# Constants in four transfers, more filler products and a reordered loop in an eight-core transformer kernel

## The diff under test

The change has three parts. First, the constants arrive in four transfers: `early` is cut ahead of the identity matrix (x, centre, mean and eps come first), and `late` is cut ahead of the mask (the weights and tables of the linear attention come first), with a semaphore of its own for each part; VectorE's bf16 copies of the identity and the mask move behind the linear attention. Second, fillers are added: ten ahead of unit 0's first transposes, 20 and 4 ahead of the two halves of the last unit's value products, 5 behind its variance product. Third, the loops are rotated, so that one step begins at another point of the cycle, and some calls change places within the cycle:

- TensorE: `scores_mask(n, 1)` comes ahead of `project_v(n, 0)`; `between_stacks(m, 3)`, the gates, comes ahead of the next unit's projections.
- ScalarE: `drain_qk(n, 0)` comes ahead of `mid_squares`; `between_stacks(m, 1)` comes earlier, between the last two activations of squares.
- VectorE: `weight_sums(n, 0)` comes ahead of `between_stacks` 0 and 2, and `invert_sums(n, 0)` ahead of 1 and 3; `between_stacks` 4 and 5 come earlier; `sum_squares(n, 2)` comes ahead of step 3 of the key root; `ffn_scale` comes ahead of `add_attention`.
- GpSimd: the same cyclic order, cut at another point.

```diff
--- before.py
+++ after.py
@@ -127,13 +127,15 @@
     return where, at
 
 
-EARLY, EARLY_COLS = layout([("x", T), ("centre", D), ("mean", 1), ("ident", 128), ("spread", 128), ("eps", 1)])
+
+EARLY, EARLY_COLS = layout([("x", T), ("centre", D), ("mean", 1), ("eps", 1), ("ident", 128), ("spread", 128)])
 LATE, LATE_COLS = layout([
     ("a_wq", A_H), ("a_wk", A_H), ("a_wv", A_H), ("a_wo", D), ("ones", 128), ("tri", T + 128),
     ("mask", TILES * CTX), ("turn", TILES * 4 * DH), ("scales", LAYERS * 4 * DH),
     ("ln_g", LAYERS), ("ln_b", LAYERS), ("b1", LAYERS * 2 * NCH), ("b2", LAYERS),
     ("gamma", 1), ("wgate", H), ("bgate", H),
 ])
+EARLY_PART, LATE_PART = EARLY["ident"][0], LATE["mask"][0]
 
 
 def build(nc):
@@ -259,7 +261,7 @@
         pv_var, pv_nvt, pv_spread = pv[:, 0:1], pv[:, 1:2], pv[:, 128:256]
         mm_both, pv_vars, pv_spreads = mm[:, 0:T], pv[:, 0:TILES], pv[:, 128:128 + T]
 
-        early_in, late_in = sem("early_in"), sem("late_in")
+        early_in, ident_in, late_in, rest_in = sem("early_in"), sem("ident_in"), sem("late_in"), sem("rest_in")
         qk_in = [sem("qk_in0"), sem("qk_in1")]
         vo_in = [sem("vo_in0"), sem("vo_in1")]
         ffn_in = [sem("ffn_in0"), sem("ffn_in1")]
@@ -343,8 +345,10 @@
                 wait(sp, y_done, TILES * (k - 1))
                 sp.dma_start(ffn_w[k % 2][:, :], ffn_dram[k % LAYERS]).then_inc(ffn_in[k % 2], 16)
 
-            sp.dma_start(early[:, :], early_dram).then_inc(early_in, 16)
-            sp.dma_start(late[:, :], late_dram).then_inc(late_in, 16)
+            sp.dma_start(early[:, 0:EARLY_PART], early_dram[:, 0:EARLY_PART]).then_inc(early_in, 16)
+            sp.dma_start(early[:, EARLY_PART:], early_dram[:, EARLY_PART:]).then_inc(ident_in, 16)
+            sp.dma_start(late[:, 0:LATE_PART], late_dram[:, 0:LATE_PART]).then_inc(late_in, 16)
+            sp.dma_start(late[:, LATE_PART:], late_dram[:, LATE_PART:]).then_inc(rest_in, 16)
             for layer in range(A_LAYERS):
                 load_attn(layer)
                 if layer != B_LAYER:
@@ -445,6 +449,8 @@
             @for_units(ALL_UNITS)
             def transpose_qk(n, j):
                 if is_ffn(n):
+                    if n == 0 and j == 0:
+                        keep_busy(10)
                     pe.wait_ge(rot_done, 4 * ffn_unit(n) + j + 1)
                 else:
                     pe.wait_ge(b_taken, 4 * (n - B_UNITS[0]) + j + 1)
@@ -486,6 +492,8 @@
             @for_units(ALL_UNITS)
             def values(m, b):
                 t = m % TILES
+                if m == UNITS - 1:
+                    keep_busy((20, 4)[b])
                 pe.wait_ge(v_set, 2 * (m + 1))
                 pe.wait_ge(own_placed, 2 * m + b + 1)
                 pe.wait_ge(before_placed, 2 * m + b + 1)
@@ -578,6 +586,7 @@
                 last.then_inc(both_vars, 1)
                 keep_busy(5)
                 pe.wait_ge(both_steps, BOTH_STEPS * (k + 1))
+                pe.wait_ge(ident_in, 16)
                 for t in range(TILES):
                     last = pe.matmul(tile(pv_spreads, t), both_rstd[:, t:t + 1].to_broadcast([128, 128]), spreader,
                                      start=True, stop=True, skip_group_check=True)
@@ -602,6 +611,8 @@
             @for_units(FFN_UNITS)
             def mid_var(m):
                 norm_var(("ffn", m))
+                if m == UNITS - 1:
+                    keep_busy(5)
 
             @for_units(FFN_UNITS)
             def mid_spread(m):
@@ -630,34 +641,34 @@
                         keep_busy((5, 2)[i - 1])
 
             for step in STEPS:
+                project_qk(step - 2, 1)
+                project_qk(step - 2, 2)
+                values(step - 3, 0)
+                project_qk(step - 2, 3)
+                values(step - 3, 1)
+                out_proj(step - 3, 0)
+                out_proj(step - 3, 1)
+                transpose_qk(step - 2, 0)
+                transpose_qk(step - 2, 1)
+                mid_centre(step - 3)
+                scores_mask(step - 2, 1)
+                project_v(step - 2, 0)
+                mid_var(step - 3)
+                scores_mask(step - 2, 0)
+                transpose_qk(step - 2, 2)
+                project_v(step - 2, 1)
+                mid_spread(step - 3)
+                scores(step - 2, 0)
+                ffn_hidden(step - 3, 1)
+                transpose_qk(step - 2, 3)
+                ffn_hidden(step - 3, 0)
+                scores(step - 2, 1)
+                ffn_out(step - 3)
+                between_stacks(step - 3, 0)
+                between_stacks(step - 3, 1)
                 between_stacks(step - 3, 2)
+                between_stacks(step - 3, 3)
                 project_qk(step - 1, 0)
-                project_qk(step - 1, 1)
-                project_qk(step - 1, 2)
-                values(step - 2, 0)
-                project_qk(step - 1, 3)
-                between_stacks(step - 3, 3)
-                values(step - 2, 1)
-                out_proj(step - 2, 0)
-                out_proj(step - 2, 1)
-                transpose_qk(step - 1, 0)
-                transpose_qk(step - 1, 1)
-                mid_centre(step - 2)
-                project_v(step - 1, 0)
-                mid_var(step - 2)
-                scores_mask(step - 1, 0)
-                scores_mask(step - 1, 1)
-                transpose_qk(step - 1, 2)
-                project_v(step - 1, 1)
-                mid_spread(step - 2)
-                scores(step - 1, 0)
-                ffn_hidden(step - 2, 1)
-                transpose_qk(step - 1, 3)
-                ffn_hidden(step - 2, 0)
-                scores(step - 1, 1)
-                ffn_out(step - 2)
-                between_stacks(step - 2, 0)
-                between_stacks(step - 2, 1)
 
         @block.scalar
         def _(act):
@@ -799,34 +810,34 @@
                     square_centred(("n2", m))
 
             for step in STEPS:
+                gelu(step - 3, 1)
+                gelu(step - 3, 2)
+                exps(step - 2, 0)
+                set_next(step - 3)
+                between_stacks(step - 3, 0)
+                exps(step - 2, 1)
+                take_v(step - 2, 1)
+                take_qk(step - 1, 0)
+                take_squares(step - 1, 0)
+                place_before(step - 2, 0)
+                take_squares(step - 1, 1)
+                take_qk(step - 1, 1)
+                place_before(step - 2, 1)
+                take_squares(step - 1, 2)
+                outputs(step - 2, 0)
+                between_stacks(step - 3, 1)
+                take_squares(step - 1, 3)
+                take_qk(step - 1, 2)
+                outputs(step - 2, 1)
                 take_qk(step - 1, 3)
                 set_mid(step - 2)
-                between_stacks(step - 3, 1)
+                drain_qk(step - 1, 0)
                 mid_squares(step - 2)
-                drain_qk(step - 1, 0)
                 drain_qk(step - 1, 1)
                 drain_qk(step - 1, 2)
                 take_v(step - 1, 0)
                 gelu(step - 2, 0)
                 drain_qk(step - 1, 3)
-                gelu(step - 2, 1)
-                gelu(step - 2, 2)
-                exps(step - 1, 0)
-                set_next(step - 2)
-                between_stacks(step - 2, 0)
-                exps(step - 1, 1)
-                take_v(step - 1, 1)
-                take_qk(step, 0)
-                take_squares(step, 0)
-                place_before(step - 1, 0)
-                take_qk(step, 1)
-                take_squares(step, 1)
-                place_before(step - 1, 1)
-                take_squares(step, 2)
-                outputs(step - 1, 0)
-                take_squares(step, 3)
-                take_qk(step, 2)
-                outputs(step - 1, 1)
 
         @block.vector
         def _(dve):
@@ -1093,9 +1104,11 @@
             both_roots(0)
             dve.tensor_tensor(a_in[:, :], both_cen[:, :], pv_spreads, ALU.mult).then_inc(a_in_set, TILES)
             dve.wait_ge(late_in, 16)
+            linear_attention()
+            dve.wait_ge(ident_in, 16)
             dve.tensor_copy(identb[:, :], ident).then_inc(halved, 1)
+            dve.wait_ge(rest_in, 16)
             dve.tensor_copy(maskb[:, :, :], mask.rearrange("p (t c) -> p t c", t=TILES)).then_inc(halved, 1)
-            linear_attention()
             dve.wait_ge(a_ymul, 2)
             dve.wait_ge(zeroed, 5)
             both_roots(1)
@@ -1132,20 +1145,32 @@
                         norm_scale_shifted(("n2", m), m % TILES)
 
             for step in STEPS:
+                ffn_gated(step - 2, 0)
+                ffn_gated(step - 2, 1)
+                ffn_gated(step - 2, 2)
+                scores_max(step - 1, 1)
+                scores_less_max(step - 1, 1)
+                weight_sums(step - 1, 0)
+                between_stacks(step - 2, 0)
+                between_stacks(step - 2, 2)
                 invert_sums(step - 1, 0)
+                between_stacks(step - 2, 1)
```

(31 more changed lines are left out.)

## The computation

```python
x = x + attn_a(layernorm(x))          # linear attention, elu(x)+1 features, H = 64
x = x + stack(layernorm(x))           # six layers, weights shared by both stacks
x = x + attn_b(layernorm(x))          # RMS norm, 16 heads of 64, window 32, gates
x = x + stack(layernorm(x))

def stack(x):
    for i in range(6):
        x = attn_layer(shift_tokens(x), Wqkv[i], q_scale[i], k_scale[i], Wo[i]) + x
        x = ffn_layer(shift_tokens(x), g[i], bln[i], W1[i], b1[i], W2[i], b2[i]) + x
    return x

def attn_layer(x, Wqkv, qs, ks, Wo):  # 16 heads of 64, window 32: each window sees itself and the one before
    q, k, v = split(x @ Wqkv)
    q, k = l2norm(q) * qs, l2norm(k) * ks
    q, k = rotate(q), rotate(k)       # rotary tables with a scale that grows along the sequence
    return local_softmax_attention(q, k, v) @ Wo

def ffn_layer(x, g, b, W1, b1, W2, b2):
    xn = (x - mean) / sqrt(var + 1e-5) * g + b
    a, gate = split(xn @ W1 + b1)     # 341 each
    return a * gelu(gate) @ W2 + b2
```

## Where the time went without the edit

| | us |
|---|---|
| median of 3 runs | 622.98 |
| lowest and highest | 621.2 to 623.11 |
| the profiled execution | 624.64 |
| its span on the slowest core | 622.8 |
| spans of the eight cores | 618.1 to 622.8 |
| TensorE busy in the span | 536.3 (86%) |
| VectorE busy | 477.6 (77%) |
| ScalarE busy | 433.8 (70%) |
| GpSimd busy | 368.8 (59%) |

### Profiler output for the unedited kernel

One profiled execution on the slowest core, in us unless ns is written; L12 is line 12 of the kernel. 1 busy time (PEld: TensorE's weight loads), 2 busy tenths in 40 slices (PEclk: granted clock), 3 DMA queues, 4 the chain that ended last, 5 costly groups with the idle time before them and its releaser, 6 DMA issues.

```text
span 622.8 us, 14390 instructions; the slowest of 8 cores (618.1 to 622.8 us)
## 1 busy us (share of the span) xinstructions
PE 536.3 (86%) x5083; PEld 354.7 (57%) x5083; DVE 477.6 (77%) x1262; ACT 433.8 (70%) x850; POOL 368.8 (59%) x471
## 2 busy tenths in 40 slices
PE   6877898899889988988977888998898899889955
PEld 3424575566556655754744645755565567557554
DVE  2468889888888888896245798888889888888842
ACT  1135877977787788776755659778877877797762
POOL 6256577558656955773131765595578558655930
PEclk8878999999999999999999999999999999999968
DMA  8600123022032220210301320230321212100000
GB/s 242 221 2 19 51 69 103 2 99 74 2 104 68 68 67 39 70 68 2 105 10 58 106 68 2 69 104 1 104 70 37 75 63 69 36 2 3 1 7 4
DMA packets 6119, 36.78 MB, mean 59 GB/s; under 512 B 672, under 2 KB 928, under 8 KB 2592
## 3 DMA queue, kind: packets, MB, share of 16 engines
q1 hardware_dynamic: 6048, 35.86, 17.6%
HBM read 35.73 MB, written 0.13 MB: 58 GB/s over the span
## 4 chain that ended last, share of the span: by engine, by line
PE 45%; ACT 15%; POOL 14%; DVE 14%; issue 9%; DMA 2%; POOLq 0%; ACTq 0%; DVEq 0%; SPq 0%
PE tp L454 7%; PE pj L441 6%; POOL dense L1224 6%; PE sc L480 5%; ACT L725 5%; PE pj L428 5%; PE mm L533 4%; ACT pr L725 4%; POOL rot L1237 4%; PE mm L547 3%; DVE sums L1009 3%; DVE turned L986 3%; PE pv L510 3%; POOL rot L1246 3%; DVE prT L1031 2%
## 5 line engine op out<-in xcount | busy, mean ns | idle before, releaser
L1211 POOL TENSOR_TENSOR pr<-pr,rs 128x512 f32<-128x512 f32 x52 | 54.0, 1042 | 190.2 <-DVE rs L1023 190.2
L428 PE MATMUL pj<-attn_w,x_in 128*128 128x512 f32 x192 | 108.6, 654 | 48.0 <-DVE turned L986 25.9
L1237 POOL TENSOR_TENSOR rot<-turned 128x512 f32<-128x512 f32 x96 | 121.1, 1271 | 18.9 <-DVE turned L986 15.9
L986 DVE TENSOR_TENSOR turned<-pj,tabs 128x1024 f32<-128x1024 f32 x96 | 116.3, 1211 | 4.8 <-ACT sq L694 3.0
L1246 POOL TENSOR_TENSOR rot<-rot,rn 128x512 f32<-128x512 f32 x96 | 99.1, 1042 | 10.7 <-DVE rn L847 7.0
L1224 POOL COPY dense<-prT 32x256 f32<-32x256 f32 x208 | 81.8, 393 | 9.6
L428 PEld LDWEIGHTS pj<-attn_w,x_in 128*128 128x128 f32 x192 | 29.5, 192 | 96.6 <-DVE turned L986 51.6
L694 ACT ACTIVATE sq<-pj 128x512 f32<-128x512 f32 x96 | 57.4, 598 | 24.9 <-PE pj L428 23.7
L737 ACT ACTIVATE dense<-prT 32x256 f32<-32x256 f32 x156 | 64.6, 414 | 7.2 <-DVE prT L1031 5.3
L454 PE MATMUL tp<-early_sb,rot 128*128 128x128 f32 x416 | 62.8, 278 | 6.5 <-POOL rot L1246 6.4
L717 ACT ACTIVATE kT<-tp 64x512 f32<-64x512 f32 x104 | 61.2, 589 | 7.4 <-PE tp L454 6.2
(11 more groups left out here) (158 smaller groups left out, 970.5 us busy)
## 6 DMA issues: line engine op xcount, KB each, us to landing
attn_w<-attn_w SPq DMA_DIRECT2D x26, 1024.0 KB, 5.2
ffn_w<-ffn_w SPq DMA_DIRECT2D x12, 533.0 KB, 3.4
late_sb<-late SPq DMA_DIRECT2D x1, 1547.5 KB, 10.6
early_sb<-early SPq DMA_DIRECT2D x1, 321.0 KB, 3.2
out<-out_sb SPq DMA_DIRECT2D x2, 64.0 KB, 1.6
```

The costliest lines, as they stand in the source:

```text
L428: pe.matmul(pj[j % 2][:, :], x, w_qk(layer)[:, j * 512:(j + 1) * 512], start=True, stop=True).then_inc(pj_filled, 1)
L986: dve.tensor_tensor(turned[:, j, :, :].rearrange("p k (h c) -> p k h c", c=DH), by_head(pj[j % 2][:, :]).unsqueeze(1).to_broadcast([128, 2 ...
L1237: pool.tensor_tensor(dst, by_cos, by_sin[:, :, ::-1, :], ALU.add).then_inc(added, 1)
```

## On the chip

The kernel now needs 1.1% less time.

| | before | after |
|---|---|---|
| median, us | 622.32 (4 runs, 621.2 to 623.11) | 614.77 (4 runs, 614.34 to 615.93) |
| profiled execution, us | 624.64 | 615.04 |
| spans of the eight cores, us | 618.1 to 622.8 | 611.2 to 613.2 |
| TensorE busy on the slowest core, us | 536.3 | 537.0 |

The ratio of the times is 0.9885, with a 95% interval of 0.9865 to 0.9905: faster by 7.55 us between the medians. In some executions several cores ran at a lower clock and took some per cent longer, and every number here leaves those out, which leaves a single execution of one experiment, the one with fillers ahead of the wait for `late`.

The account below looks back on a forecast made before the run. Three TensorE waits, each followed by low-clock work, were taken as the bound: for `late`, unit 0's rotated keys and the last unit's placed weights. 5.7 + 1.5 + 2.8 + 2.0 = 12.0 us, taken as 11.5, gave 611.5 us, range 607 to 617.

Parts of the forecast that it names:

- The start, forecast at 5.7 us: Before unit 0: products start 3.2 us sooner without the wait for `late`; full clock and shorter fillers bring it to 5.7 us.
- the first part of `late` would land before `a_in` was ready: At the start: only the first 426 KB of `late`'s 1,547 KB gate the products, expected in before `a_in`.
- The 0.4 us from `early`'s shorter first part: At the start: `early`'s shorter first part gains about 0.4 us, so the products start near 8.6 us.
- Unit 0, forecast at 1.5 us: Wait for rotated keys: ten fillers take some 2.1 us of 3.0 us; work behind at full clock, about 1.5 us.
- The last unit and the tail, forecast at 2.8 us: At the end: fillers cover some 4.3 of a 6.4 us wait; value products 1.5 us net, hidden products 1.3 us.
- 1.5 us net: Last unit: value products halve, but the second half needs weights near 604.3 us, behind four fillers: 1.5 us net.
- The order, forecast at 2.0 us at the four units around the middle: Around the middle block: first weight sum no longer behind a norm, 0.5 us each, 2 us; ordinary units counted as nothing.
- The way to the other side that the prediction named: New order costs 0.6 us in each of 26 units, 15.6 us, time 627 us; chance of slower 0.03.

## Looking back

### Why the prediction was right on the time and wrong on its largest term

The forecast was 611.5 us with a range of 607 to 617, and the kernel took 614.77 us. The direction was right; the gain was 7.55 us where 11.5 were forecast. The time fell inside the range because the range was 10 us wide: the start and unit 0 were forecast 5.5 us too high together, and the other terms missed by less than 1 us each, partly against each other.

**The main cause.** The gain has several places, and the largest is the end of the kernel. On the median of the eight cores the whole change gave 7.0 us: 1.7 us before unit 0's output projection, 0.8 us in the twenty ordinary units, 1.1 us in the four units around the middle, 2.2 us in the last unit and 1.2 us behind it. In the last unit two parts of the change need each other. With the fillers alone TensorE waited 2.04 us behind the twenty fillers, its clock fell on five of eight cores, and the unit kept its 24.4 us on these. With the whole change the wait is 1.32 us, the clock holds on all eight cores and the unit takes 22.1 us. With the whole change and only the weight sum put back behind the output sum, the wait was 2.04 us again, the clock fell on six of eight cores, the unit took 24.4 us on these, and the ratio to the kernel before went from 0.9885 to 0.9920. Taken alone, the new order gave the ratio 0.9961, the four transfers 0.9977 and the fillers 0.9982 (an interval that reaches 1.0002): together 0.80%, where the whole change gave 1.15%. By the intervals of the four ratios that difference is 0.35% give or take 0.34%, so the times alone hardly show that the parts meet; the timelines of the last unit do.

**The start, forecast at 5.7 us: the step that failed.** The prediction took the wait for `late` (from 9.00 us to 11.83 us) and the half clock behind it from the profile's page, which is that of the slowest core (core 5), and counted both as the kernel's. On that one core the sum was nearly right: with the four transfers alone core 5 reached unit 0 5.9 us sooner. It also said rightly that the first part of `late` would land before `a_in` was ready: the 416 KB landed 4.7 to 6.8 us after their issue at 1.65 us. (It wrote 426 KB, in thousands of bytes, beside 1,547 KB in units of 1,024.) But before the change the first attention product began at 10.4 to 11.6 us on the other cores, and on five of the eight cores at full clock. The median core reached unit 0's output projection 1.7 us sooner with the whole change (57.0 to 55.3 us), the slowest core of the profiled execution 5.0 us sooner, and the time, whose slowest core differs from run to run, fell by about 1 us with the four transfers alone (621.54 to 620.73 us; ratio 0.9977, which is 1.4 us). The profiled execution of before, at 624.64 us, took longer than each of the 29 others of that kernel.

**The 0.4 us from `early`'s shorter first part.** Not there. That part lands at most 3.1 us after its issue at 0.74 us, so by 3.8 us, but the first norm's product began at 4.87 to 5.01 us on every core after the change: nine fillers stand ahead of it, and at half clock they run from 1.19 us to 5.0 us at 0.43 us each. On core 5 of before the product began at 4.45 us because that core's clock had risen early. In this kernel the fillers, and not the transfer, set that start. The page "TensorE: Matmul & The Clock Gate" of the Trainium skill says under "Part 1: The HAM clock gate" that the engine starts in the slow state, that sustained work releases it, and that the moment varies from run to run. What these traces show goes with that, from core to core of one execution: with the same nine fillers in front, the same two products took 0.59 us on some cores and 1.06 us on others.

**Unit 0, forecast at 1.5 us.** The mechanism was right: four transposes took 0.66 us on every core after the change, where four at half clock had taken about 1.1 us. The size was less. The median core's first attention product came 0.8 us sooner (10.8 to 10.0 us), and the way from there to unit 0's output projection became 1.0 us shorter (46.6 to 45.6 us), of which the four transfers alone gave 0.4 us.

**The last unit and the tail, forecast at 2.8 us.** Measured 2.2 us and 1.2 us, so 3.4 us: nearly right, but for a reason that the prediction did not have. It counted the whole of it to the fillers. Without the new order they gave nothing in the last unit on the median core. It had seen that four fillers stand in front of the second half, but its 1.5 us net supposed a clock that holds; with the fillers alone it fell, and the four took 1.89 us.

**The order, forecast at 2.0 us at the four units around the middle.** Measured 1.1 us there. Another 1.0 us came in the last unit, where the output sum stood in front of the weight sum in the same way, and about 0.4 us in each ten ordinary units, which had been counted as nothing. The way to the other side that the prediction named, 0.6 us lost in each unit through the key drain ahead of the squares and the moved mask product, was wrong: ordinary units grew no longer. Which of those moves makes them 0.04 us shorter was not separated.

**Typical core and slowest core.** The spans of the cores say where most of the missing 0.35% lies. In the kernel before, on the same chip, the median core spanned 618.4 us; with the transfers alone 617.8 us, with the fillers alone 615.8 us, with the order alone 616.0 us. That is 0.6, 2.6 and 2.5 us, 5.7 us together, where the whole change gave 7.0 us (618.6 to 611.6 us in the profiled executions), and the missing 1.3 us is about what the last unit gives beyond the new order alone (2.2 against 1.0 us). Of the fillers' 2.6 us only 1.1 us by the ratio, or 1.6 us between the medians, reached the time, because the time is the slowest core's, and with the fillers alone that core stood 2.4 us behind the median core, with the whole change 1.5 us, before 1.4 us. In the last unit of the kernel with the fillers alone the clock fell on some cores and not on others (24.4 against 22.9 us), and in its start the cores stood up to 3.7 us apart when they reached unit 0.

**What stays open.** How much of the slowest core's distance comes from the start and how much from the last unit was not separated. Nor was a kernel run without the four fillers ahead of the second half.

### What to carry to other kernels

Before a wait on the page is priced, compare the same line on all cores and the page's execution with the others: the page is the slowest core's, and here the wait for a transfer at the start was 2.1 to 3.0 us on three cores and 0.5 to 1.7 us on five. In this kernel fillers in a wait paid only where the rest of the wait was short enough for the clock to hold (1.32 us, and not 2.04 us on most cores), so price the wait that stays behind them, and price any filler in front of real work at half clock too. On an engine that executes in order, look for work that is ready but queued behind something that waits for another engine: filling 0.56 us of idle time there was worth 1 us in the last unit alone, and more with the fillers.

### What the hardware showed that was not expected

With one and the same wait of 2.04 us after twenty fillers, the granted clock fell on six cores and held on two (value products 1.28 to 1.91 us against 1.09 us), in one execution of the kernel with the weight sum put back; in the kernel with the fillers alone it fell on five and held on three. After waits of 1.32 to 1.34 us it held on all eight. So the same instruction stream took 24.4 or 22.9 us in the last unit, core by core, and no single core's trace shows that.
